# Projections cut in halves and spread over a quarter's steps, the layer norm's pass moved from VectorE to ScalarE, the denominators' sums from VectorE to GpSimd

**Trace summary.** The page is one execution under the profiler, slowest core; times in us unless marked ns, Lnnn a source line. Parts: engine busy times, 40 slices in busy tenths (PEclk is TensorE's granted clock), DMA queues, the critical chain, the costliest instruction groups (busy, mean ns, idle before and its releaser), DMA issues.

```text
span 2385.9 us, 57873 instructions
## 1 busy us (share of the span) xinstructions
PE 2251.9 (94%) x21300; PEld 1995.9 (84%) x21300; DVE 1714.2 (72%) x4311; ACT 1498.3 (63%) x4302; POOL 1440.9 (60%) x1821
## 2 busy tenths in 40 slices
PE   5999999999999999999999999979999999999999
PEld 5888788888888888878888888858989898989897
DVE  4788788887888878888888888875555555555553
ACT  2777777777777777777777777764444444444443
POOL 5456655665565665665566566527766666666663
PEclk8999999999999999999999999989999999999999
DMA  6455655655565655565565566456656565656561
GB/s 163 114 129 123 179 125 131 162 146 124 151 162 120 150 155 127 122 181 127 131 167 146 118 160 155 111 156 209 228 188 210 183 216 184 214 180 212 181 216 57
DMA packets 349915, 376.46 MB, mean 158 GB/s; under 512 B 169663, under 2 KB 235327, under 8 KB 347585
## 3 DMA queue, kind: packets, MB, share of 16 engines
q1 hardware_dynamic: 327616, 322.52, 50.1%
q0 software_dynamic: 22016, 50.24, 6.3%
HBM read 196.50 MB, written 88.23 MB: 119 GB/s over the span
## 4 chain that ended last, share of the span: by engine, by line
PE 57%; DVE 21%; SPq 8%; issue 6%; DMA 4%; ACT 2%; POOL 1%; DVEq 0%; POOLq 0%; ACTq 0%
DVE prob L915 10%; PE p_score L529 9%; PE p_turn L529 9%; PE p_proj L293 8%; PE p_proj L551 8%; SPq L1356 7%; PE p_turn L382 5%; PE p_att L551 4%; PE p_proj L303 4%; PE p_att L403 3%; PE p_score L368 3%; DVE den L937 2%; PE p_misc L502 2%; DVE xn L813 2%; DMA q_land<-stage 2%
## 5 line engine op out<-in xcount | busy, mean ns | idle before, releaser
L915 DVE CUSTOM_DVE_ANT_0 prob<-p_score,mask 128x384 f32<-128x384 f32 x768 | 576.0, 828 | 139.6 <-PE p_score L368 136.9
L648 ACT ACTIVATE prob<-prob,neg_max 128x384 f32<-128x384 f32 (+1 forms) x1024 | 595.1, 582 | 16.6
L382 PE MATMUL p_turn<-ident,prob 128*128 128x128 f32 x2816 | 433.3, 278 | 12.0 <-ACT prob L648 7.5
L293 PE MATMUL p_proj<-xt,wt 128*128 128x256 f32 x3072 | 393.3, 282 | 9.7 <-DVE xt L833 7.6
L368 PE MATMUL p_score<-ks,qn 96*128 96x384 f32 (+1 forms) x1024 | 342.4, 391 | 63.3 <-DVE row_max L915 55.4
L293 PEld LDWEIGHTS p_proj<-xt,wt 128*128 128x128 f32 x3072 | 383.8, 191 | 17.1 <-issue 17.1
L382 PEld LDWEIGHTS p_turn<-ident,prob 128*128 128x128 f32 x2816 | 331.5, 142 | 44.4 <-ACT prob L648 9.7
L662 ACT ACTIVATE probT<-p_turn 128x512 f32<-128x512 f32 x448 | 261.9, 585 | 139.3 <-PE p_turn L382 139.0
L1185 POOL CAST stage<-stage 128x256 fp32r<-128x256 f32 x256 | 101.6, 397 | 340.2 <-ACT stage L617 339.6
L368 PEld LDWEIGHTS p_score<-ks,qn 96*128 96x128 f32 x1024 | 170.0, 192 | 126.0 <-DVE row_max L915 114.1
L1198 POOL CAST qn<-q_land 96x1024 fp32r<-96x1024 f32 x128 | 257.4, 2019 | 0.0
(11 more groups left out here) (135 smaller groups left out, 4081.4 us busy)
## 6 DMA issues: line engine op xcount, KB each, us to landing
q_land<-stage SPq DMA_DIRECT2D x512, 64.0 KB, 2.0
ks<-stage SPq DMA_DIRECT2D x512, 64.0 KB
wraw<-in_L_ffn_w_gate SPq DMA_DIRECT2D x32, 1024.0 KB, 5.6
wraw<-in_L_ffn_w_up SPq DMA_DIRECT2D x32, 1024.0 KB, 6.7
wraw<-in_L_ffn_w_down SPq DMA_DIRECT2D x32, 1024.0 KB, 5.2
res<-in_L_attn_x SPq DMA_DIRECT2D x64, 256.0 KB, 3.3
sum_rows<-res SPq DMA_DIRECT2D x64, 256.0 KB, 3.0
xn_rows<-xn SPq DMA_DIRECT2D x64, 256.0 KB, 3.0
```

The source lines that it names most:

```text
L293: m = e.matmul(p_proj[:, r, 0:QT], wt[:, which, a, k, f * P:(f + 1) * P], xt[:, b, k, :], start=i == 0, stop=i == 3 * KT - 1)
L382: m = e.transpose(p_turn[:, n % 2, g * P:(g + 1) * P], prob[:, (s * QH + g) % SR, jj * P:(jj + 1) * P], ident[:])
L648: a = e.activation(prob[:, slot, 0:wd], prob[:, slot, 0:wd], ACT.Exp, bias=neg_max[:, par, T, g:g + 1], scale=SCALE, accum_out=row_sum[:, ...
L915: e.tensor_tensor_reduce(prob[:, slot, 0:CH * wd].rearrange("p (t c) -> p c t", c=CH), p_score[:, g % 2, 0:CH * wd].rearrange("p (c t) -> ...
```

**Old kernel.**

| what | value |
|---|---|
| time, median of 3 runs | 2386.78 us (2384.96 to 2390.41) |
| the profiled execution's own time | 2387.74 us |
| span in the profile | 2385.9 us |
| TensorE (PE) busy | 2251.9 us, 94% |
| VectorE (DVE) busy | 1714.2 us, 72% |
| ScalarE (ACT) busy | 1498.3 us, 63% |
| GpSimd (POOL) busy | 1440.9 us, 60% |
| chain that ended last | PE 57%, DVE 21%, DMA issue on SyncE 8%, issue 6% |

**Task.**

```python
def reference(x, Wq, bq, Wk, bk, Wv, bv, w_router, w_gate, w_up, w_down):   # x: (8, 1024, 512) f32
    xn = _layernorm(x)
    ...
    # attention on xn: H, W_SIZE = 16, 128; D = 32
    q = (xn @ Wq.T + bq).reshape(b, H, s, D)
    k = (xn @ Wk.T + bk).reshape(b, H, s, D)
    v = (xn @ Wv.T + bv).reshape(b, H, s, D)
    mask = (j >= i - W_SIZE) & (j < i + W_SIZE)
    scores = jnp.where(mask, qk, 0.0) * scale
    probs = jax.nn.softmax(scores, axis=-1)      # masked scores are 0, so far keys count too
    out = jnp.einsum('bhij,bhjd->bhid', probs, v)
    ...
    # mixture of experts on xn: 32 experts, top 1, capacity 320, hidden width 512
    buf = zeros.at[slot].set(xn)
    y = einsum(silu(buf @ w_gate) * (buf @ w_up), w_down)
    ...
    return x + attention + (xn + gated y)
```

**Change tried.** Every projection is issued as two halves of six matmuls, and the halves are put on both sides of a step's second pair of scores by a table. The first two halves go to the end of T = 7 of the quarter before. Of the two transposes of x, one moves to the end of T = 6, and the other stays in T = 7 but goes to another bank of PSUM. The normalising pass goes to ScalarE as one activation with a scale and a shift, at the end of T = 5 and 6; the shift costs GpSimd two more small operations behind the Newton iteration, which moves from T = 3 to T = 4. The statistics move from T = 2 to T = 3. Product and sum of the denominators go from VectorE to GpSimd, the reciprocal goes behind the sum with the far keys. The doubling of the landed queries and keys is cut in two transfers, the moves to q_land and ks go a step later, the storing of the values to T = 7, and their fetch to T = 0 of the next quarter.

```diff
+        NEWTON = 14
+        def x_bank(tt):
+            return p_misc[:] if tt >= 2 * TPQ and tt % TPQ else p_proj[:, tt % TPQ, :]
+        SPLITS = ((0,), (1, 2), (3,), (4, 5), (6, 7), (), (), ())
+        FIRST = (0, 1)
+        BETWEEN = ((2,), (3, 4), (7, 8), (9, 10), (13, 14, 15), (), (), ())
+        AFTER = ((), (5, 6), (), (11, 12), (), (), (), ())
...
-            def project(q, which, f):
+            def project(q, which, f, half):
...
-                for i in range(3 * KT):
+                for i in range(6 * half, 6 * half + 6):
                     k, (a, b) = i // 3, TERMS[i % 3]
                     m = e.matmul(p_proj[:, r, 0:QT], wt[:, which, a, k, f * P:(f + 1) * P], xt[:, b, k, :],
                                  start=i == 0, stop=i == 3 * KT - 1)
-                m.then_inc(s_proj, 1)
+                if half:
+                    m.then_inc(s_proj, 1)
...
-            def chunk(q, T, n):
+            def piece(q, n):
+                project(q, n // (2 * KT), n // 2 % KT, n % 2)
+            def between(q, T):
                 if q + 1 >= NQ:
                     return
-                if T < 3:
-                    project(q + 1, T // 2, 2 * (T % 2) + n)
-                elif T in (3, 4) and n == 0:
-                    project(q + 1, 1, T - 1)
-                elif T in (5, 6) and n == 0:
-                    project_v(q + 1, T - 5)
+                for n in BETWEEN[T]:
+                    piece(q + 1, n)
+                if T in (5, 6):
+                    project_v(q + 1, T - 5, 0)
+            def after(q, T):
+                if q + 1 < NQ:
+                    for n in AFTER[T]:
+                        piece(q + 1, n)
+                    if T in (5, 6):
+                        project_v(q + 1, T - 5, 1)
...
             # TensorE, step(s)
-                if T == 7 and q + 2 < NQ:
-                    turn_x((q + 2) * TPQ)
                 if more:
                     scores(s + 1, 0)
                     scores(s + 1, 1)
-                chunk(q, T, 0)
-                chunk(q, T, 1)
                 if T == 7 and q + 2 < NQ:
                     turn_x((q + 2) * TPQ + 1)
+                between(q, T)
...
                     scores(s + 1, 3)
                 turn_probs(s, 1)
+                after(q, T)
                 weigh_pair(s)
...
                 turn_probs(s, 2)
+                if T == 6 and q + 2 < NQ:
+                    turn_x((q + 2) * TPQ)
+                if T == 7 and q + 2 < NQ:
+                    for n in FIRST:
+                        piece(q + 2, n)
...
             # ScalarE
+            def layer_norm(tt):
+                q, j = divmod(tt, TPQ)
+                w.wait_ge(s_newton, NEWTON * (q + 1))
...
+                e.activation(xn[:, j, :], res[:, tt % XR, :], ACT.Identity, bias=shift[:, j:j + 1],
+                             scale=rstd[:, j:j + 1]).then_inc(s_xn, 1)
...
                 turned(s, 2)
+                if T in (5, 6) and q + 2 < NQ:
+                    layer_norm((q + 2) * TPQ + T - 5)
...
             # VectorE
-            def layer_norm(tt):
...
-                e.tensor_scalar(xn[:, j, :], res[:, tt % XR, :], moments[:, j, 0:1], rstd[:, j:j + 1], ALU.subtract,
-                                ALU.mult).then_inc(s_xn, 1)
...
             def far_weigh(s):
...
-                e.tensor_tensor(tg(den[:, par, four, :]), tg(n_out[:, four, :]), eo, ALU.mult).then_inc(s_den, 1)
-                w.wait_ge(s_den, 3 * h + 1)
-                e.tensor_tensor(tg(den[:, par, four, :]), tg(den[:, par, four, :]), tg(row_sum[:, par, four, :]),
-                                ALU.add).then_inc(s_den, 1)
-                w.wait_ge(s_den, 3 * h + 2)
-                e.reciprocal(tg(rden[:, par, four, :]), tg(den[:, par, four, :])).then_inc(s_den, 1)
             def far_add(s):
...
                 e.tensor_tensor(far_e[:], p_misc[:], far_e[:], ALU.add).then_inc(s_add, 1)
+                w.wait_ge(s_dsum, 2 * h + 2)
+                w.wait_ge(s_norm, 4 * h)
+                e.reciprocal(tg(rden[:, par, four, :]), tg(den[:, par, four, :])).then_inc(s_den, 1)
...
-                    if T == 2:
+                    if T == 3:
                         for tt in range((q + 2) * TPQ, (q + 3) * TPQ):
                             norm_stats(tt)
                         norm_scale(q + 2)
-                    if T in (4, 5):
-                        layer_norm((q + 2) * TPQ + T - 4)
...
             # GpSimd
+                e.tensor_scalar(newton[:], rstd[:], -1.0, 0.0, ALU.mult, ALU.add).then_inc(s_newton, 1)
+                w.wait_ge(s_newton, n + 1)
+                e.tensor_tensor(shift[:], moments[:, :, 0], newton[:], ALU.mult).then_inc(s_newton, 1)
...
+            def denominators(s):
...
+                e.tensor_tensor(total, tg(n_out[:, four, :]), eo, ALU.mult).then_inc(s_dsum, 1)
+                w.wait_ge(s_dsum, 2 * h + 1)
+                e.tensor_tensor(total, total, tg(row_sum[:, par, four, :]), ALU.add).then_inc(s_dsum, 1)
...
-                    for f in range(2 * (T % 2), 2 * (T % 2) + 2):
-                        stage_split(q + 1, T // 2, f)
-                if ahead and T in (3, 4):
-                    stage_split(q + 1, 1, T - 1)
+                if ahead:
+                    for n in SPLITS[T]:
+                        stage_split(q + 1, n // KT, n % KT)
                 if ahead and T >= 4:
                     copy_q(q + 1, T - 4)
                 if T == 4 and ahead:
                     scatter_slots(q + 1)
                 if q + 2 < NQ:
-                    if T == 3:
+                    if T == 4:
                         newton_steps(q + 2)
...
             # SyncE, step(s)
-                    if T == 2:
-                        double(q + 1, 0)
-                    if T == 6:
-                        double(q + 1, 1)
-                    if T == 7:
-                        fetch_v(q + 1)
-                if ahead:
-                    if T < 3:
-                        move(q + 1, T // 2, T % 2)
+                    if T == 1:
+                        move(q + 1, 0, 0)
+                    if T == 2:
+                        move(q + 1, 0, 1)
+                    if T == 3:
+                        double(q + 1, 0, 0)
+                        double(q + 1, 0, 1)
+                        move(q + 1, 1, 0)
                     if T == 4:
                         move(q + 1, 1, 1)
-                    if T == 6:
+                    if T == 5:
+                        double(q + 1, 1, 0)
+                        double(q + 1, 1, 1)
+                    if T == 7:
                         store_v(q + 1)
+                if T == 0 and 0 < q < NQ:
+                    fetch_v(q)
```

More of the change, by code:

```diff
@@ L145, in build @@
         newton = sb1("newton", [P, TPQ])
+        shift = sb1("shift", [P, TPQ])
         tri = sb1("tri", [P, P], BF16)
@@ L220, in build @@
         s_vsum, s_vsplit, s_vturn, s_frow = sem("s_vsum"), sem("s_vsplit"), sem("s_vturn"), sem("s_frow")
-        s_far, s_fare, s_den, s_fin, s_add, s_norm = (sem(n) for n in (
-            "s_far", "s_fare", "s_den", "s_fin", "s_add", "s_norm"))
+        s_far, s_fare, s_dsum, s_den, s_fin, s_add, s_norm = (sem(n) for n in (
+            "s_far", "s_fare", "s_dsum", "s_den", "s_fin", "s_add", "s_norm"))
         s_late = [sem(f"s_late{i}") for i in range(LR)]
@@ L276, in turn_x @@
                 w.wait_ge(s_xn, tt + 1)
-                w.wait_ge(s_vadd, TPQ * (q - 1) + j + 1)
+                if q < 2 or j == 0:
+                    w.wait_ge(s_vadd, TPQ * (q - 1) + j + 1)
+                else:
+                    w.wait_ge(s_add, 2 * (q - 2) + 1)
                 for k in range(KT):
-                    m = e.transpose(p_proj[:, j, k * P:(k + 1) * P], xn[:, j, k * P:(k + 1) * P], ident[:])
+                    m = e.transpose(x_bank(tt)[:, k * P:(k + 1) * P], xn[:, j, k * P:(k + 1) * P], ident[:])
                 m.then_inc(s_xturn, 1)
-            def project(q, which, f):
+            def project(q, which, f, half):
                 r = f % 2
@@ L290, in project @@
                     w.wait_ge(s_pout, n - 1)
-                for i in range(3 * KT):
+                else:
+                    w.wait_ge(s_vadd, TPQ * q)
+                for i in range(6 * half, 6 * half + 6):
                     k, (a, b) = i // 3, TERMS[i % 3]
@@ L294, in project, with project_v @@
                                  start=i == 0, stop=i == 3 * KT - 1)
-                m.then_inc(s_proj, 1)
-            def project_v(q, t):
+                if half:
+                    m.then_inc(s_proj, 1)
+            def project_v(q, t, half):
                 w.wait_ge(s_whi, 3 * KT)
@@ L304, in project_v @@
                                  start=i == 0, stop=i == 3 * KT - 1)
-                m.then_inc(s_projv, 1)
+                if half:
+                    m.then_inc(s_projv, 1)
             def router_products(q):
@@ L363, in scores @@
```

(103 more changed lines are left out.)

**Estimate beforehand.** TensorE was taken to bound the attention, idle for 26.8 of 500 us. 39 us saved there less 7 us for copies delayed on ScalarE gave 32 us less: 2,355 us, range 2,322 to 2,386 us.

**Effect.** The edit cost 8.5% of the run time.

The changed kernel takes 2587.48 us (2586.60 to 2593.09) against 2386.39 us: 1.0845 times as long, with a 95% interval of 1.0824 to 1.0865, or 201 us more. The forecast was 2,355 us.

What follows compares the result with a forecast made beforehand.

Steps and rivals of the forecast that it cites:

- the product's 16.1 us in 500: VectorE in the attention: the denominators' product, 128x16 elements at 768 ns each, counted as extra work taken away.
- the risk of one engine waiting for a late GpSimd: ScalarE's new pass waits for the Newton chain, holding the exponentials: 2 us in 30 quarters, 60 us, about 2,408 us; slower 0.16.
- T = 7 given two halves: Step T = 7 of the attention, which had no projection, gets two halves; listed among the gains without its own size.
- The sum: Whole attention: 39 us saved from TensorE's idle time, less 7 us for delayed copies, 32 us less; no matmul removed.
- 12 us in 500: TensorE's idle time in the attention: two thirds of 15.1 us bank waits and most of 2.7 us split waits saved.
- 3.26 stretches: Length of the attention in stretches of 500 us, about 1,630 us behind its start; reordering can save at most about 87 us.
- the 39 us of relief: Whole attention: TensorE's waits behind VectorE's extra work shortened, 12 us of 500, or 39 us in all.
- the 0.58 us estimated: ScalarE's normalising pass, by its copies of the same size: 20 passes, 11.7 us where 123 us are free.
- put at 7 us: ScalarE's passes delay copies that TensorE's transposes wait for: 2 us of 500, 7 us in all.

**Why the prediction was wrong.**

**The main cause.** The change made VectorE's reciprocal of the denominators depend on two sums on GpSimd that its other parts had made late. VectorE waited 167.8 us for them, 2.8 us at a time, with the masks and row maxima of the next scores held behind the reciprocal. TensorE's waits for them rose from 55.4 to 132.9 us, and its granted clock in the attention fell from 0.99 to 0.94. Moving only these two operations, 0.2 us each, a step earlier in GpSimd's order brought the kernel from 2587 to 2400.7 us; putting them back on VectorE brought it to 2400.3 us. So 187 of the 201 us hang on that wait.

**The step that failed first: the denominators were booked as work taken off VectorE, without the result coming back.** The forecast counted the product's 16.1 us in 500 as removed and put nothing down for VectorE's wait for its result. It took the risk of one engine waiting for a late GpSimd to be ScalarE's, at the Newton chain, and priced it at 2 us a quarter. That was the right kind of stall on the wrong engine: ScalarE waited 25.7 us in the whole run for the chain's end, 10.8 of it in one wait, while VectorE waited 167.8. Each quarter of the attention has eight steps, T = 0 to 7, and the sums come in T = 1 and 5. In T = 5 of a quarter read from the trace they came behind T = 4's splits, copy, two scatters and fourteen operations of the Newton chain, which the same change had put into T = 4 or left there, and behind T = 5's own copy. In T = 1 they came behind a split that itself waited for ScalarE, which came to its part behind that step's exponentials. In the kernel before, GpSimd had stood idle 2.0 and 4.2 us ahead of its normalising in such a quarter, and the same two sums put there alone cost no wait: that kernel took 2347.7 us, 1.8% less than before.

**The second step: T = 7 given two halves was booked as a gain.** These are the first two half projections of the next quarter. TensorE came to them before VectorE had split the second part of x: in one place read, in the kernel with the denominators early, they start 0.10 us after that split ends. Waits of this kind took 38.3 us in the changed kernel and 42.9 us once the denominators were early; with the two halves back in T = 0 they were 2.3 us, and the time fell by another 21 us, to 2380.0 us.

**The third step: matmul time was taken as fixed.** The sum had only idle time in it. In two stretches of nearly the same work, of 1,425 us before and 1,625 us after, 132 of the 200 us more were idle time of TensorE and 68 us were matmuls taking longer. After an idle gap of 2.52 us, six matmuls of the value projection took 2.90 us instead of 1.64 us, and the stretch of 5.7 us from there had a granted clock of 0.70, between the levels of 1.2 and 2.4 GHz; ahead of the gap it was 1.00. The Trainium skill, "TensorE: Matmul & The Clock Gate", Part 1, describes the same thing from the other side: the throttled state is the default, and activity releases it. The trace agrees: in the kernel with the denominators early, a stretch of 5.1 us behind an idle gap of 1.83 us had 0.67, with TensorE busy for 5.07 of them, and the 8 us after it 1.00.

**Smaller sizes.** The forecast scaled its 12 us in 500 by 3.26 stretches, an attention of 1,630 us. In the kernel before the first score starts at 57.4 us and the last reciprocal of the denominators at 1610.2 us, so it is about 1,550 us, 3.1 stretches, and the attention ends near 1,610 us and not near 1,690. That takes about 2 us off the 39 us of relief. The pass on ScalarE took 0.80 us each, not the 0.58 us estimated; TensorE's waits for it, put at 7 us, were 21.2 us in the changed kernel and 8.8 us once the denominators were early. No run put the pass back on VectorE, so its whole price is not shown.

**What held.** VectorE's extra work did hold TensorE back in the kernel before: with the denominators alone moved, TensorE's waits for VectorE's row maximum fell from 55.4 to 20.7 us, and the kernel gained 42 us, about the 39 us of relief that the forecast had put down for the whole change. With the rest of the change in place taking the denominators off VectorE gained nothing: early on GpSimd and back on VectorE, the kernel took 2400.7 and 2400.3 us.

**What stays open.** With the denominators early and the two halves back in T = 0 the changed kernel still takes 2380 us, 32 us more than the kernel before with the denominators alone moved. Its trace shows 31.4 us of waits for the keys' second copy and 17.4 us for a bank that VectorE's weighing of the far keys frees late, but neither was tried by itself, nor was the spreading of the halves or ScalarE's pass on its own.

**What to carry to other kernels.**

Work moved to an idle engine is only off the path if its result is ready when the first engine asks for it: find the place in the new engine's program order, add up what stands before it in that step, and look at what else the change moves there. A cheap result wanted by an in-order engine belongs as early in the producer's order as its inputs allow; two operations of 0.2 us in the wrong place cost 187 us here, and the same two in a good place gained 42 in the kernel before and nothing in the changed one. When TensorE is nearly full, price a new gap with the slower matmuls behind it, here half as much again as the idle time.

**What the runs showed of the hardware that was not expected.**

The product of the denominators, 128x16 elements on VectorE, took 154 to 2,345 ns in the kernel before, with a median of 180. In one place read from the trace, it ran beside a copy on GpSimd and ended with it. VectorE's timeline before:

```profile
816.81 1.74 DVE L937 TENSOR_TENSOR den<-n_out,e_out 128x16 f32<-128x16 f32 x1
```

GpSimd's timeline before:

```profile
816.50 2.00 POOL L1198 CAST qn<-q_land 96x1024 fp32r<-96x1024 f32 x1
```

The copy ends at 818.50, the product at 818.55. The Trainium skill, "SBUF — State Buffer", section "Who interferes with whom", says that a VectorE instruction with two inputs in SBUF contends with a GpSimd instruction that reads SBUF, and that the order of issue decides which of them blocks. The trace agrees in this place, where the copy had begun 0.31 us ahead of the product; no run here varied it by itself. On GpSimd the same product took 0.21 to 0.23 us in the changed kernel. With the denominators back on VectorE and the rest of the change in place it took 154 to 732 ns there, and the move to GpSimd gained nothing. So the long products are a likely part of the 42 us that the move gained in the kernel before, but that is not shown by itself.
